# Two graph layers over one adjacency matrix: another order of row blocks in the second sweep

## The edit

Sweep 2 visits the same 64 units in another order. Row block 1 is no longer visited early: all its fourteen units come last, and row block 4, last before, ends at unit 49. The last units of row blocks 0, 5, 2, 7, 3, 6, 4 and 1 are now 23, 29, 31, 33, 37, 41, 49 and 63 (before: 0, 1, 7, 2, 3, 5, 6 and 4 at 23, 31, 37, 41, 45, 51, 55 and 63). Row block 5 now follows row block 0 in the same bank, at unit 24, and row block 7 follows row block 2 at unit 32. The steps of each row block get other lags, and some steps of sweep 1's last row block and of the end move by up to three places.

```diff
-VISITS2 = [(0, range(4, 7)), (1, range(1, 7)), (2, range(2, 4)), (0, range(7, 8)), (2, range(4, 7)), (1, range(7, 8)), (3, range(3, 5)),
-           (7, range(7, 8)), (3, range(5, 6)), (2, range(7, 8)), (3, range(6, 8)), (5, range(5, 8)), (6, range(6, 8)),
-           (4, range(4, 8))]
+VISITS2 = [(0, range(4, 7)), (2, range(2, 7)), (3, range(3, 6)), (0, range(7, 8)), (5, range(5, 8)), (2, range(7, 8)),
+           (7, range(7, 8)), (3, range(6, 8)), (6, range(6, 8)), (4, range(4, 8)), (1, range(1, 8))]
...
-AH2 = {0: 0, 1: 1, 2: 2, 3: 0, 7: 1, 5: 1, 6: 0, 4: 2}
+AH2 = {0: 0, 2: 1, 3: 2, 5: 0, 7: 1, 6: 0, 4: 1, 1: 2}
...
 LAGS = [
-    (3, 2, 8, 9, 10, 11, 12, 14, 15, 15, 16, 18, 19, 21),
-    (4, 3, 9, 10, 11, 12, 13, 15, 15, 16, 18, 18, 19, 21),
-    (4, 3, 8, 8, 9, 10, 11, 13, 14, 15, 18, 19, 19, 23),
-    (4, 4, 8, 9, 10, 11, 14, 16, 17, 18, 19, 22, 22, 24),
-    (4, 4, 9, 11, 12, 13, 14, 15, 15, 16, 17, 18, 19, 21),
-    (4, 4, 8, 12, 13, 13, 16, 18, 19, 21, 21, 21, 22, 24),
-    (4, 4, 9, 11, 13, 15, 15, 16, 17, 17, 20, 20, 23, 23),
-    (1, 1, 6, 8, 12, 13, 11, 12, 13, 16, 18, 18, 21, 22),
+    (3, 3, 8, 10, 11, 12, 13, 14, 13, 14, 15, 15, 17, 19),
+    (3, 3, 8, 10, 11, 12, 13, 14, 15, 16, 17, 18, 19, 23),
+    (3, 3, 8, 11, 12, 13, 13, 14, 15, 16, 17, 18, 19, 24),
+    (4, 4, 9, 16, 17, 18, 19, 20, 21, 22, 23, 24, 25, 30),
+    (4, 4, 9, 15, 16, 17, 18, 19, 20, 21, 22, 23, 24, 26),
+    (4, 4, 9, 20, 21, 25, 28, 29, 30, 31, 32, 33, 34, 36),
+    (4, 4, 9, 15, 19, 23, 24, 25, 26, 27, 28, 29, 30, 32),
+    (4, 4, 9, 14, 18, 22, 20, 21, 22, 25, 28, 28, 31, 32),
 ]
...
 TAIL_LAGS = [
-    (6, 9, 13, 14, 13, 15, 16),
-    (13, 13, 15, 20, 21, 22, 22),
+    (6, 10, 15, 15, 15, 17, 18),
+    (13, 16, 17, 22, 21, 24, 24),
 ]
...
-LAST_PE = {"degree": 0, "layer0": 4, "layer1": 7, "layer2": 10, "merge": 13}
-LAST_ACT = {"sums": 5, "relu0": 9, "degree_sqrt": 9, "relu1": 10, "relu2": 10, "sqrt": 14}
-LAST_DVE = {"bm": 8, "degree_value": 9, "degree": 10, "add": 11, "stats": 12, "moments": 13, "invert": 14, "newton": 15,
-            "norm": 16, "high": 17, "low": 18}
+LAST_PE = {"degree": 0, "layer0": 4, "layer1": 7, "layer2": 8, "merge": 13}
+LAST_ACT = {"sums": 7, "relu0": 9, "degree_sqrt": 9, "relu1": 11, "relu2": 11, "sqrt": 14}
+LAST_DVE = {"bm": 8, "degree_value": 9, "degree": 10, "add": 11, "stats": 12,
+            "moments": 13, "invert": 14, "newton": 15, "norm": 17, "high": 17, "low": 19}
...
-                    if i == 1:
+                    if BEFORE2[i] is None and AH2[i] == 1:
                         pe.wait_ge(s_part, NB - 1)
-                    elif i == 2:
+                    elif BEFORE2[i] is None:
                         pe.wait_ge(s_hid, (NB - 1) * HID_STEPS + 2)
                     else:
                         pe.wait_ge(s_agg, ROWS2.index(BEFORE2[i]) + 1)
```

## The computation

```python
def branch(v, eps, W, b):                       # used for x and for x2
    ax = adj @ v
    h = ax + (1.0 + eps[0]) * ax
    for i in range(3):
        h = relu(h @ W[i].T + b[i])
    return h
merged = concatenate((branch(x, ...1), branch(x2, ...2)), axis=1)
x = layernorm(x + merged @ Wm.T + bm)

d = sum(adj, axis=1) ** -0.5
x = layernorm(x + relu((d[:, None] * adj * d[None, :]) @ x @ W))
```

## The kernel as it stood

| | before |
|---|---|
| time, median of 3 runs | 609.82 us (609.09 to 611.29) |
| profiled execution, its own time | 610.26 us |
| span of the profile | 608.4 us |
| TensorE busy | 594.6 us, 98% |
| VectorE busy | 499.7 us, 82% |
| ScalarE busy | 299.4 us, 49% |
| granted TensorE clock, mean | 0.994 |

### Profiler output for the unedited kernel

One profiled execution on the slowest core, in us unless ns is written; L12 is line 12 of the kernel. 1 busy time (PEld: TensorE's weight loads), 2 busy tenths in 40 slices (PEclk: granted clock), 3 DMA queues, 4 the chain that ended last, 5 costly groups with the idle time before them and its releaser, 6 DMA issues.

```text
span 608.4 us, 7492 instructions
## 1 busy us (share of the span) xinstructions
PE 594.6 (98%) x2752; PEld 491.6 (81%) x2752; DVE 499.7 (82%) x801; ACT 299.4 (49%) x406; POOL 4.7 (1%) x13
## 2 busy tenths in 40 slices
PE   8999999999999999999999999999999999999994
PEld 4787887888888888888888888888888877888893
DVE  4999999989798959785968596677476965999997
ACT  5745643553363245324532272225454255778885
POOL 0000000000000000000000000000000000000001
PEclk9999999999999999999999999999999999999997
DMA  8865774554454326433543453343474646899962
GB/s 312 318 243 179 238 228 137 189 164 148 138 173 161 124 98 193 153 105 103 181 132 103 138 163 114 104 138 107 143 260 148 207 157 199 297 382 346 341 232 88
DMA packets 32997, 112.31 MB, mean 185 GB/s; under 512 B 3968, under 2 KB 4864, under 8 KB 32960
## 3 DMA queue, kind: packets, MB, share of 16 engines
q1 hardware_dynamic: 32112, 109.73, 53.6%
q0 software_dynamic: 560, 1.84, 0.8%
q10 hardware_dynamic: 288, 0.26, 0.2%
HBM read 109.71 MB, written 2.10 MB: 184 GB/s over the span
## 4 chain that ended last, share of the span: by engine, by line
PE 76%; DVE 17%; DMA 3%; issue 2%; SPq 1%; ACT 1%; DVEq 0%; ACTq 0%
PE sum L865 17%; PE sum L867 17%; PE sum L866 17%; PE ah L865 5%; PE ah L867 5%; PE ah L866 5%; DVE a_lo L524 5%; DVE rowacc L541 5%; PE mix L899 2%; DMA part<-x 2%; DVE x_lo L524 1%; PE mlp L880 1%; PE mlp L883 1%; PE mlp L881 1%; DMA raw<-adj 1%
## 5 line engine op out<-in xcount | busy, mean ns | idle before, releaser
L365 ACT ACTIVATE a_hi<-raw 128x1024 fp32r<-128x1024 f32 x155 | 163.2, 1061 | 205.9 <-PE ah L867 138.9
L524 DVE TENSOR_TENSOR a_lo<-raw,a_hi 128x1024 fp32r<-128x1024 f32 x155 | 188.7, 1222 | 72.0 <-ACT a_hi L365 71.5
L865 PE MATMUL sum<-a_hi,x_hi 128*128 128x512 f32 x512 | 202.1, 395 | 2.9 <-DVE a_lo L524 2.9
L866 PE MATMUL sum<-a_lo,x_hi 128*128 128x512 f32 x512 | 199.7, 390 | 0.0
L867 PE MATMUL sum<-a_hi,x_lo 128*128 128x512 f32 x512 | 199.6, 390 | 0.0
L541 DVE TENSOR_TENSOR rowacc<-rowacc,raw 128x1024 f32<-128x1024 f32 x120 | 146.3, 1219 | 0.1
L865 PEld LDWEIGHTS sum<-a_hi,x_hi 128*128 128x128 f32 x512 | 96.3, 188 | 24.7 <-issue 3.4
L867 PEld LDWEIGHTS sum<-a_hi,x_lo 128*128 128x128 f32 x512 | 96.2, 188 | 20.3
L866 PEld LDWEIGHTS sum<-a_lo,x_hi 128*128 128x128 f32 x512 | 96.4, 188 | 19.8 <-issue 0.4
L524 DVE TENSOR_TENSOR x_lo<-raw,x_hi 128x1024 fp32r<-128x1024 f32 x44 | 52.4, 1216 | 5.2 <-ACT x_hi L365 5.2
L365 ACT ACTIVATE x_hi<-raw 128x1024 fp32r<-128x1024 f32 x44 | 44.9, 1056 | 12.6 <-PE ah L867 6.8
(11 more groups left out here) (111 smaller groups left out, 558.7 us busy)
## 6 DMA issues: line engine op xcount, KB each, us to landing
raw<-adj SPq DMA_DIRECT2D x199, 512.0 KB, 3.8
res<-x SPq DMA_DIRECT2D x7, 256.0 KB, 5.2
part<-x SPq DMA_DIRECT2D x7, 256.0 KB, 7.2
out<-res POOLq DMA_DIRECT2D x7, 256.0 KB, 2.3
wts<-weights SPq DMA_DIRECT2D x1, 576.0 KB, 5.2
raw<-adj SPq DMA_DIRECT2D x2, 256.0 KB, 3.5
out<-res SPq DMA_DIRECT2D x2, 128.0 KB, 1.7
res<-x ACTq DMA_DIRECT2D x1, 128.0 KB, 3.4
```

The source lines that it names most:

```text
L365: nc.scalar.activation(hi[:, c], slot(n), ACT.Copy).then_inc(s_hi, 1)
L524: nc.vector.tensor_tensor(lo[:, c], slot(n), hi[:, c].bitcast(F32), ALU.subtract).then_inc(s_lo, 1)
L865: nc.tensor.matmul(acc[:, :], w_hi[:, wc], hi[:, ac], start=first, stop=False)
L866: nc.tensor.matmul(acc[:, :], w_hi[:, wc], lo[:, ac], start=False, stop=False)
```

## On the chip

Change in run time: +0.94%.

The changed kernel takes 615.69 us (median of 4 runs, 614.54 to 616.66) against 609.84 us for the kernel before (4 runs, 609.09 to 611.29): 5.85 us more. The ratio is 1.0094, 95% interval 1.0079 to 1.0109. The profiled execution took 614.54 us, the fastest of the four, and its span is 612.7 us, 4.3 us more than before. What is read from its trace is therefore about 1.6 us short of the difference of the medians (1.15 us on this side, 0.42 us on the other).

A forecast was written before the change was run, and what follows sets the result against it. TensorE was taken to bound the kernel, with VectorE nearly as full. Added 2.3 us, less 2.3 given back at the end and 0.5 for the left half, gave 609.3, rounded to 609.4 us, range 607.4 to 611.8.

The forecast's parts named there:

- no change as the likeliest case: Whole kernel: time within 0.3% of the kernel before, chance 0.53; faster 0.25, slower 0.22.
- VectorE was taken to stand ready at both handovers: Row blocks 5 and 7 starting in just-ended banks: TensorE waits about 0.9 us each, 1.8 us together.
- strongest way to the other side: At both bank handovers VectorE arrives late as several row blocks end together: 2 us or more each, about 612 us.
- waits for splits were put at nothing: From the end of sweep 1 to the last product, TensorE never waits for a split.
- The sum for TensorE: End of TensorE's work: some 2.3 us later, near 600.5, from 1.8 us of handovers and 0.5 us of half-width products.
- the half-width products: Last row block in halves: a unit costs 1.44 against 1.36 us, six more units so computed, 0.5 us added.
- what is given back at the end: After the last product: the right half's sum is ready at about 600.6, as late as before, giving back 2.3 us.
- the left half is out of the way: In the tail: the right half's left partner is further on, worth some 0.5 us gained.

The follow-up runs named there:

- two variants that kept the handovers: The changed kernel with row block 6's add and statistics two units later: 614.40 us; or with row block 0's two units later: 614.54 us.

## Review

### Why the prediction of no change was wrong

The prediction was 609.4 us, range 607.4 to 611.8, with no change as the likeliest case. The kernel became 5.85 us slower (615.69 against 609.84 us).

**Main cause, shown for about half of the loss.** Two row blocks now begin in the PSUM bank of the row block that ended one unit before, and TensorE stands still until VectorE has taken the sum out: 0.79 us and 2.31 us in the trace of the changed kernel. With these two row blocks in banks of their own and the order of everything else kept, the kernel took 612.94 us (ratio to the kernel before 1.0052 instead of 1.0094, intervals apart): about 2.8 of the 5.85 us (2.6 by the ratios). The traces of the two kernels show only 1.45 us of it, because TensorE then waits longer for VectorE's low parts of the units (the splits). Conversely, one such handover put into the order of before, with one of its sums taken a unit earlier, made TensorE wait 1.74 us there, and the kernel took 1.4 us more (ratio 1.0020, interval 1.0005 to 1.0035). The wait cannot simply be left out: the next row block's first product would overwrite the sum. Beyond that the Trainium skill, "PSUM — Partial Sum Buffer", section "PSUM bank collisions raise a hardware error", says that two engines must not touch the same part of a bank at once and that software has to guard the bank; no run here tries it.

**The step that failed first: VectorE was taken to stand ready at both handovers, 0.9 us each, 1.8 together.** It was read from one row of the kernel before, in which VectorE waited 0.76 us for row block 0's last product. For the first handover that was right (0.79 us). For the second it was not: eight units later several row blocks' ends run at once, and row block 0's add (0.69 us), a split and row block 0's statistics (0.86 us) stood in VectorE's order just before the taking of the sum. By the starts of TensorE's products the two handovers cost 0.95 and 2.47 us, 3.4 together. With the add and the statistics put two units later the second wait fell from 2.31 to 0.94 us. That agrees with the Trainium skill, "PSUM — Partial Sum Buffer", section "Engine vs sequencer instructions", by which VectorE's queue is strictly first in, first out. The prediction's strongest way to the other side named just this mechanism, but priced it at 612 us.

**The step that was left out: waits for splits were put at nothing.** The prediction said that TensorE never waits for a split, as in the kernel before, and added up the loss for TensorE alone. But VectorE's last split came 5.45 us later as well (start 598.44 instead of 592.99). VectorE waited 1.81 us for a unit's high part (0.69 us before, 0.73 us with own banks), in part because ScalarE stood behind a product that TensorE makes only after the first handover, and 0.75 us for row block 5's last product; and the add and statistics of row block 6 (1.5 us) stand before the last split, where the kernel before had those of another row block behind it. TensorE then waits 1.1 us for the last splits. So there were two engines without slack, and shortening one wait alone brought little: the kernel with the second handover's wait cut to 0.94 us took 614.54 us (ratio 1.0093), no gain shown. With own banks and the add and statistics put behind the last split it took 612.23 us (ratio 1.0034).

**The sum for TensorE.** Expected: its last product 2.3 us later. Measured: 5.43 us later (603.34 instead of 597.91). By the starts of the products the handovers make 3.4 of it, the waits for the last splits 1.5, and the half-width products 0.5 as expected (three of them in 0.36 us, where three of 512 columns take 0.68).

**The step whose number held, but not for free: what is given back at the end.** The prediction gave back 2.3 us, because VectorE took the right half's sum 2.66 us after the last product started, and would now be there at once. It was: 603.66, 0.32 us after 603.34. That is 2.34 us. But VectorE is there in time only because half of its other work stands before the last split, and TensorE's wait for the last splits is the price of that. With this work behind the last split, and own banks, that wait fell, but VectorE took the right half's sum 1.54 us after the last product's start (601.79 and 600.25), and only 1.1 us were given back. The prediction counted the gain and not the price.

**The step with the wrong sign: the left half is out of the way, 0.5 us gained.** The tail from the right half's sum to the end of the span became 1.2 us longer: 612.7 - 603.66 = 9.04 us against 608.4 - 600.57 = 7.83 us. In the kernel before, the left half's product came well ahead of the right one's, and its add ahead of the right half's sum; ScalarE took up the right half's product 1.44 us after that sum was taken:

```profile
598.68 0.71 PE L989 MATMUL sum<-wts,hid 128*128 128x128 f32 x4 [0.49 <-DVE hid L743]
...
601.04 0.85 PE L989 MATMUL sum<-wts,hid 128*128 128x128 f32 x4 [1.66 <-DVE hid L743]
...
602.01 0.61 ACT L407 ACTIVATE rowacc<-sum,dinv 128x128 f32<-128x128 f32 x2
```

In the changed kernel the left sum is ready at 601.7 us, but its product stands behind the right half's products in TensorE's order (as before), starts at 603.46 in one row with the right one's (x8), and the left half's add comes at 604.76, behind the right half's sum. ScalarE, which has the left half's steps first, reaches the right half only 2.69 us after its sum was taken:

```profile
606.35 0.61 ACT L406 ACTIVATE rowacc<-sum,dinv 128x128 f32<-128x128 f32 x2
```

Two things lie behind this. The lead of the left product over the right one, 2.36 us before, is gone. And the change itself puts the left half's add behind the right half's sum in VectorE's order (`TAIL_LAGS`: the left add goes from 13 to 15, the right sum stays at 13). With own banks and the late add and statistics the lead was back (1.88 us), the left add still stood behind the right sum, and the tail was 8.61 us, still 0.8 us longer than before. So the lost lead is worth about 0.4 of the 1.2 us by that trace; that the new order makes the rest was not tested by a run.

The sum by measured terms is 5.43 - 2.34 + 1.21 = 4.3 us, the difference of the spans. Against the prediction the handovers are 1.6 us too low, the waits for splits 1.5 us, and the tail 1.7 us.

**The rest, not fully shown.** The medians differ by 1.6 us more than the profiled executions. In two variants that kept the handovers the trace shows TensorE's clock at 0.50 for over 3 us after waits (once right behind the second handover, once behind two waits for splits). This may have happened in the other three runs of the changed kernel too, which took 615.29 to 616.66 us at a mean granted clock of 0.994 or 0.995, where the profiled one took 614.54 us at 0.997. But they have no trace, and the mean alone does not show it: the kernel before has 0.994 with a clock that falls only past 601 us, when its sums on TensorE are done.

With both causes put right 2.3 us were left (ratio 1.0034). Counted from row block 0's sum, that kernel's trace has TensorE's last product 2.7 us later than before: 1.9 by four waits for splits, 0.5 by the half-width products, the rest restarts after waits. Of this 1.1 us are given back, and the tail adds 0.8. No run takes these apart: row block 5's sum taken one unit later brought VectorE's last split 0.76 us forward, but no gain in the ratio (1.0045, interval 1.0030 to 1.0060).

### What to carry to other kernels

Before two accumulations follow each other in one bank, look at what the engine that empties it has in its own order up to that point at that place, not at another place; its whole queue, not only its copy, is the length of the wait. When two engines are both nearly full, add up the loss for both: a wait of one holds up the other through the third, and where one wait is taken away another can grow. Work put before the last piece that the other needs delays that piece, and put behind it delays the end, so count both. In a tail that works in two halves, look at whether the first half's product and add still go ahead of the second's.

### What the hardware showed beside it

TensorE's clock fell after short waits. In one variant a wait of 2.31 us was followed by a granted clock of 0.50 (1.2 GHz) from about 551 to 554.3 us, while the same wait of 2.31 us in the changed kernel's profile left it at 1.00. In another, waits of 0.87 and 0.96 us, the second 1.9 us after the first, were followed by 0.50 from about 600 to 603.4 us; the changed kernel's waits of 0.17 and 0.96 us at the same place were not. With products 0.43 us apart instead of 0.23, the first dip cost about 1.6 us on TensorE: from the restart to the start of row block 7's last product it took 5.11 us instead of 3.53, and VectorE, which had not waited for this product in the changed kernel, waited 1.35 us for it. That one execution meets it and the next does not fits the Trainium skill, "TensorE: Matmul & The Clock Gate", Part 1, which says of the warm-up at a kernel's start that the watching unit runs free of that start and that the effect is run-variable.
